# Transposes of merged weights, values and normed tiles: from TensorE through PSUM to DMA from SBUF to SBUF

**Profiler page.** How to read it: one execution, slowest core, us unless ns; L and a number is a source line. 1 busy time by engine, 2 the same in 40 slices (tenths; PEclk the granted TensorE clock), 3 DMA queues, 4 the chain that set the end, 5 groups by cost and what they waited for, 6 DMA issues and landing times.

```text
span 4677.8 us, 65511 instructions; the slowest of 8 cores (4663.3 to 4677.8 us)
## 1 busy us (share of the span) xinstructions
PE 4406.6 (94%) x21952; PEld 2012.8 (43%) x21952; DVE 2732.7 (58%) x2758; ACT 2884.3 (62%) x2978; POOL 798.2 (17%) x363
## 2 busy tenths in 40 slices
PE   2899998999999999999999999999999999999999
PEld 2444443444444444444444444444444444434444
DVE  5677761566666666666666666666666666682111
ACT  6544441677777777777777777777777777790000
POOL 1455551100100000010010100001001010003331
PEclk6999999999999999999999999999999999999999
DMA  6454445332233223223223323322322332225552
GB/s 190 144 166 164 148 164 161 116 113 100 96 112 110 101 101 112 99 96 119 103 101 106 107 96 101 119 101 101 113 100 96 108 113 92 82 89 200 190 188 117
DMA packets 186442, 565.27 MB, mean 121 GB/s; under 512 B 55888, under 2 KB 88656, under 8 KB 158800
## 3 DMA queue, kind: packets, MB, share of 16 engines
q1 hardware_dynamic: 175328, 527.50, 33.2%
q10 hardware_dynamic: 10800, 33.58, 1.8%
HBM read 451.99 MB, written 109.05 MB: 120 GB/s over the span
## 4 chain that ended last, share of the span: by engine, by line
PE 75%; DVE 12%; issue 5%; ACT 5%; DMA 1%; SPq 0%; POOL 0%; DVEq 0%; ACTq 0%; POOLq 0%
PE pj L561 25%; PE psA L606 16%; PE avb L623 16%; PE psA L681 9%; DVE rec L878 9%; PE psA L524 3%; ACT pT L1085 2%; DVE st L705 2%; PE mc L505 2%; PE mc L572 2%; ACT abf L971 1%; PE mc L512 1%; DVE tf L778 1%; DMA xc<-s_xn 1%; PE mc L633 1%
## 5 line engine op out<-in xcount | busy, mean ns | idle before, releaser
L1085 ACT ACTIVATE pT<-psA,negc 128x1024 bf16<-128x1024 f32 x2048 | 2257.5, 1117 | 866.9 <-PE psA L606 861.7
L561 PE MATMUL pj<-xc,WT 128*128 128x512 bf16 x6144 | 1646.7, 380 | 21.8 <-DMA xc<-s_xn 20.7
L606 PE MATMUL psA<-qT,kT 128*128 128x512 bf16 x4096 | 1220.8, 380 | 4.4 <-ACT pT L1085 4.2
L623 PE MATMUL avb<-pT,vh 128*128 128x512 bf16 x4096 | 1198.7, 379 | 0.4 <-ACT pT L1085 0.4
L561 PEld LDWEIGHTS pj<-xc,WT 128*128 128x128 bf16 x6144 | 601.2, 98 | 747.9 <-issue 26.8
L859 DVE TENSOR_TENSOR tre<-pT 128x4096 bf16<-128x4096 bf16 x256 | 585.4, 2287 | 104.8 <-ACT pT L1085 104.8
L878 DVE RECIPROCAL rec<-mc 128x512 f32<-128x512 f32 x128 | 429.8, 3358 | 332.8 <-PE mc L633 332.8
L623 PEld LDWEIGHTS avb<-pT,vh 128*128 128x128 bf16 x4096 | 399.4, 98 | 487.4 <-issue 8.9
L606 PEld LDWEIGHTS psA<-qT,kT 128*128 128x128 bf16 x4096 | 363.6, 98 | 432.5 <-issue 109.4
L791 DVE TENSOR_TENSOR wbf<-mc,wst 128x512 bf16<-128x512 f32 x232 | 160.4, 691 | 564.6 <-PE mc L505 564.6
L421 POOL TENSOR_TENSOR sq<-qT 128x512 bf16<-128x512 bf16 x128 | 133.0, 1039 | 2036.6 <-ACT qT L1048 2036.6
(11 more groups left out here) (102 smaller groups left out, 2558.1 us busy)
## 6 DMA issues: line engine op xcount, KB each, us to landing
xc<-s_xn SPq DMA_DIRECT2D x128, 2048.0 KB, 8.1
xr<-x SPq DMA_DIRECT2D x32, 1024.0 KB, 7.1
s_r<-xr SPq DMA_DIRECT2D x32, 1024.0 KB, 3.9
rr<-s_r SPq DMA_DIRECT2D x32, 1024.0 KB, 5.2
out<-rr ACTq DMA_DIRECT2D x32, 1024.0 KB, 4.0
wst<-wq SPq DMA_DIRECT2D x16, 1024.0 KB, 5.4
s_xn<-xnT SPq DMA_DIRECT2D x32, 512.0 KB, 6.2
wst<-wk SPq DMA_DIRECT2D x16, 1024.0 KB, 5.5
```

The source lines that it names most:

```text
L561: ins = pe.matmul(pj[G % 2].ap(), WT[p][h % 2][:, ic * 128:(ic + 1) * 128], xv[:, :, ic, :], start=(ic == 0), stop=(ic == NCH - 1), skip_g ...
L606: ins = pe.matmul(psA[U % 2][:, j * 512:(j + 1) * 512], kT[h % 2][:, kt * 128:(kt + 1) * 128], qT[h % 2][:, qc * 512:(qc + 1) * 512], star ...
L623: ins = pe.matmul(avb.ap(), vh[h % 2][:, kt * 128:(kt + 1) * 128], pT[HF % 3][:, (kt % 16) * 512:(kt % 16 + 1) * 512], start=(kt == 0), st ...
L1085: act.activation(pT[HF % 3][:, (U % 8) * 1024:(U % 8 + 1) * 1024], psA[U % 2].ap(), AF.Exp, bias=negc[h % 2][:, 2:3]).then_inc(S("exd"), 1)
```

**Timings so far.**

| | before |
|---|---|
| time, median of 3 runs | 4702.71 us (4679.17 to 4796.72) |
| the profiled execution: time, span of its slowest core | 4679.7 us, 4677.8 us |
| TensorE matmul busy | 4406.6 us (94%) |
| VectorE busy | 2732.7 us (58%) |
| ScalarE busy | 2884.3 us (62%) |
| GpSimd busy | 798.2 us (17%) |
| mean DMA rate | 121 GB/s, the SyncE queue's packets 33.2% of 16 engines' span |
| granted TensorE clock, mean of a core | 0.983 to 0.996 |
| chain that ended last | PE 75%, DVE 12%, issue 5%, ACT 5%, DMA 1% |

**Task.**

```python
xn = layernorm(x)
q, k, v = (lora_linear(xn, W, b, Bm, Am) for each of q, k, v)   # x W^T + b + 0.5 (x B^T) A^T
attn = softmax(q k^T * 128 ** -0.5)                             # per head
a = lora_linear(attn v, Wo, bo, Bo, Ao)
s = sign(layernorm(xn) * gamma + beta)
f = (s @ sign(fw - rowmean(fw))^T + fb) * alpha
out = x + a + f
```

**Change tried.** The sixteen 128 x 128 blocks of a merged weight block and of a normed tile, and the four of a chunk of values, are transposed by one `dma_start_transpose` each, issued by SyncE, from the tile straight into its destination in SBUF. The transposing matmuls and the copies out of PSUM go. A weight block now takes four small steps, two in a round, where it took six, three in a round. Its load (`wst`) is issued by SyncE just after the transposition of the block before; it used to be issued right after the last sum of the block before, ahead of its transposition. TensorE and VectorE wait for the completion of the DMA (`ld_wt`, `ld_v0`, `ld_v1`, `ld_xt`) where they waited for the copies.

```diff
@@ SyncE @@
+            def turn_w(j):
+                m, row = w_block(j)
+                sp.wait_ge(S("mce"), mcn["w", 4 * j + 3] + 1)
+                if j >= 6:
+                    if m == 3:
+                        sp.wait_ge(S("pjm"), 3 * NQC * (min(row, 14) + 1))
+                    else:
+                        sp.wait_ge(S("st_wo"), 16 * (row - 1))
+                sp.dma_start_transpose(w_target(j).ap().rearrange("p (c n) -> p c n", n=128),
+                                       wbf.ap()).then_inc(S("ld_wt"), 16)
+            def load_w(j):
+                m, row = w_block(j)
+                sp.dma_start(wst.ap(), (wq_d, wk_d, wv_d, wo_d)[m].ap()[row * 128:(row + 1) * 128, :]).then_inc(
+                    S("ld_w"), 16)
+            def turn_x(t):
+                sp.wait_ge(S("xnb"), t + 1)
+                if t >= 1:
+                    sp.wait_ge(S("st_xn"), 16 * t)
+                sp.dma_start_transpose(xnT.ap().rearrange("p (c n) -> p c n", n=128), xnbf.ap()).then_inc(
+                    S("ld_xt"), 16)
+            def store_x(t):
+                sp.wait_ge(S("ld_xt"), 16 * (t + 1))
+                sp.dma_start(s_xn.ap()[t], xnT.ap()).then_inc(S("st_xn"), 16)
...
+                store_x(t)
                 if t + 1 < NT:
-                    sp.wait_ge(S("tevX"), 2 * (t + 2))
-                    sp.dma_start(s_xn.ap()[t + 1], xnT.ap()).then_inc(S("st_xn"), 16)
+                    turn_x(t + 1)
+                if t in (3, 5, 7, 9, 11, 13):
+                    turn_w((t - 3) // 2)
+                    load_w((t - 1) // 2)
...
+            def turn_v(C):
+                sp.wait_ge(S("pje"), 3 * C + 3)
+                h = C // NQC
+                c0 = (C % NQC) * 512
+                sp.dma_start_transpose(vh[h % 2][:, c0:c0 + 512].rearrange("p (c n) -> p c n", n=128),
+                                       vTs[C % 2].ap()).then_inc(S(f"ld_v{C % 2}"), 16)
...
-                    if ws and qc % 2 == 1 and ws[0] // 6 + 1 < NB:
-                        m, row = w_block(ws[0] // 6 + 1)
-                        sp.wait_ge(S("mce"), mcn["w", ws[0]] + 1)
-                        sp.dma_start(wst.ap(), ...).then_inc(S("ld_w"), 16)
+                    if QC > 0 and C - 1 < H * NQC:
+                        turn_v(C - 1)
...   # the store of the round before (s_o) stands here, as it did
+                    if ws and qc % 2 == 1:
+                        j = ws[1] // 4
+                        turn_w(j)
+                        if j + 1 < NB:
+                            load_w(j + 1)
@@ TensorE @@
-            def transposes_x(t): ...
             def transposes_a(t):
                 pe.wait_ge(S("sgn"), t + 1)
-                pe.wait_ge(S("tevX"), 2 * t + 1)
...
-                j, k = divmod(e, 6)
+                j, k = divmod(e, 4)
...
-                    for i in range(8):
-                        ic = (k - 4) * 8 + i
-                        ins = pe.transpose(pt[:, i * 128:(i + 1) * 128], wbf[:, ic * 128:(ic + 1) * 128], ident.ap())
...
                         if C % NQC == 0:
-                            pe.wait_ge(S("mce"), mcn["w", w_last(2, h)] + 1)
+                            pe.wait_ge(S("ld_wt"), 16 * (w_block_of(2, h) + 1))
...
-            def v_rows(C): ...
@@ VectorE @@
-            def evict_x(t): ...
             def w_evict(e, bank):
-                j, k = divmod(e, 6)
+                j, k = divmod(e, 4)
+                dve.wait_ge(S("mcm"), mcn["w", e] + 1)
+                if k == 0:
+                    dve.wait_ge(S("ld_w"), 16 * (j + 1))
+                    if j:
+                        dve.wait_ge(S("ld_wt"), 16 * j)
+                cols = slice(k * 512, (k + 1) * 512)
+                dve.tensor_tensor(wbf[:, cols], bank.ap(), wst[:, cols], ALU.add).then_inc(S("mce"), 1)
-            def v_evict(C): ...
@@ ScalarE, norm_x and the eviction of the values @@
-                    act.wait_ge(S("trX"), 2 * t)
+                    act.wait_ge(S("ld_xt"), 16 * t)
...
-                        act.wait_ge(S("mcm"), mcn["vt", C - 2] + 1)
+                        act.wait_ge(S(f"ld_v{C % 2}"), 16 * (C // 2))
```

More of the change, by code:

```diff
@@ L169, in mc_next @@
         mcn[key] = len(mcn)
-    for e in range(36):
+    for e in range(24):
         mc_next(("w", e))
     for c in range(NQC):
-        if c:
-            mc_next(("vt", c - 1))
         mc_next(("nq", c))
         mc_next(("nk", c))
-    mc_next(("vt", NQC - 1))
     def w_events(h, qc):
-        n = 24 if h < 14 else 12 if h == 14 else 0
-        return [36 + 24 * h + i for i in range(3 * qc, 3 * qc + 3) if i < n]
+        n = 16 if h < 14 else 8 if h == 14 else 0
+        return [24 + 16 * h + i for i in range(2 * qc, 2 * qc + 2) if i < n]
     for h in range(H):
@@ L191, in build_nc @@
                 mc_next(("w", ws[0]))
[L192 to L196, removed]
             if QC > 0:
@@ L201, in build_nc @@
             if ws:
-                mc_next(("w", ws[2]))
+                mc_next(("w", ws[1]))
             if C < H * NQC:
@@ L221, in w_target, with w_block_of @@
         return WT[0][0] if j == 62 else WT[1][0] if j == 63 else WT[0][row % 2]
-    def w_last(m, h):
-        j = 3 * h + m if h < 2 else 6 + 4 * (h - 2) + 1 + m
-        return 6 * j + 5
+    def w_block_of(m, h):
+        return 3 * h + m if h < 2 else 6 + 4 * (h - 2) + 1 + m
     LAST = H * NQC - 1
@@ L265, in _ @@
             sp.dma_start(wst.ap(), wq_d.ap()[0:128, :]).then_inc(S("ld_w"), 16)
-            wj = 1
+            def turn_w(j):
[21 more added lines that the diff above has]
+                sp.dma_start(s_xn.ap()[t], xnT.ap()).then_inc(S("st_xn"), 16)
+            turn_x(0)
             for t in range(NT):
@@ L276, in _ @@
                         S(f"ldx{(t + 3) % 4}"), 16)
-                if t == 0:
-                    sp.wait_ge(S("tevX"), 2)
-                    sp.dma_start(s_xn.ap()[0], xnT.ap()).then_inc(S("st_xn"), 16)
+                store_x(t)
                 if t + 1 < NT:
-                    sp.wait_ge(S("tevX"), 2 * (t + 2))
-                    sp.dma_start(s_xn.ap()[t + 1], xnT.ap()).then_inc(S("st_xn"), 16)
[L284 to L289, removed]
+                    turn_x(t + 1)
+                if t in (3, 5, 7, 9, 11, 13):
+                    turn_w((t - 3) // 2)
+                    load_w((t - 1) // 2)
                 if t in (24, 25):
@@ L294, in _ @@
                                  s_xn.ap()[4 * c:4 * c + 4].rearrange("t p n -> p t n")).then_inc(S(f"ld_xc{c}"), 16)
-            assert wj == 6
             sp.wait_ge(S("res"), 2 * NT)
@@ L298, in _ @@
                 S(f"st_r{(NT - 1) % 4}"), 16)
-            sp.wait_ge(S("mce"), mcn["w", 33] + 1)
-            sp.dma_start(wst.ap(), wo_d.ap()[0:128, :]).then_inc(S("ld_w"), 16)
             sp.wait_ge(S("st_xn"), 16 * NT)
@@ L303, in _ @@
                 sp.wait_ge(S(f"st_r{s}"), 16 * (NT // 4))
+            def turn_v(C):
[4 more added lines that the diff above has]
+                                       vTs[C % 2].ap()).then_inc(S(f"ld_v{C % 2}"), 16)
             for c in range(2, NQC):
+                turn_v(c - 2)
                 sp.wait_ge(S("pjm"), 3 * (c - 1))
@@ L309, in _ @@
                              s_xn.ap()[4 * c:4 * c + 4].rearrange("t p n -> p t n")).then_inc(S(f"ld_xc{c % 2}"), 16)
+            turn_v(NQC - 2)
+            turn_v(NQC - 1)
             sp.dma_start(cst.ap(), bo_d.ap()[0:1, :].to_broadcast([128, D])).then_inc(S("ld_cst"), 16)
@@ L334, in _ @@
                     ws = w_events(h, qc)
-                    if ws and qc % 2 == 1 and ws[0] // 6 + 1 < NB:
-                        m, row = w_block(ws[0] // 6 + 1)
-                        sp.wait_ge(S("mce"), mcn["w", ws[0]] + 1)
-                        sp.dma_start(wst.ap(), (wq_d, wk_d, wv_d, wo_d)[m].ap()[row * 128:(row + 1) * 128, :]).then_inc(
-                            S("ld_w"), 16)
+                    if QC > 0 and C - 1 < H * NQC:
+                        turn_v(C - 1)
                     if h == H - 1 and qc == 0:
@@ L344, in _ @@
                         sp.wait_ge(S("st_wo"), 16 * H)
-                        sp.wait_ge(S("mce"), mcn["w", 6 * NB - 1] + 1)
+                        sp.wait_ge(S("ld_wt"), 16 * NB)
                         sp.dma_start(woT.ap(), s_wo.ap()).then_inc(S("ld_wo"), 16)
@@ L351, in _ @@
                                      ostg[P % 2].ap()).then_inc(S(f"st_o{P % 2}"), 16)
-                    for e in ws:
-                        j, k = divmod(e, 6)
-                        if w_block(j)[0] == 3 and k == 5:
-                            o = w_block(j)[1]
-                            sp.wait_ge(S("mce"), mcn["w", e] + 1)
+                    if ws and qc % 2 == 1:
[3 more added lines that the diff above has]
+                            load_w(j + 1)
+                        m, o = w_block(j)
+                        if m == 3:
+                            sp.wait_ge(S("ld_wt"), 16 * (j + 1))
                             sp.dma_start(
```

(48 more changed lines are left out.)

**After the run.** Slower: a run takes 1.8% more time than it did.

| | before | after |
|---|---|---|
| time, median of 4 runs | 4690.94 us (4676.63 to 4796.72) | 4770.88 us (4764.68 to 4907.9) |
| ratio, 95% interval | 1 | 1.0176 (1.0125 to 1.0228) |
| span of the profiled execution, slowest core | 4677.8 us | 4769.5 us |
| start to first sign matmul | 141.2 us | 150.1 us |
| first to last sign matmul (first stage) | 570.0 us | 727.5 us |

A forecast was written before the change was run, and what follows sets the result against it. TensorE's own instructions were taken to set the second stage's pace; 80 us less for transposing matmuls and 45 us more at changes of heads made about 35 us faster, 4670 us, range 4590 to 4900 us.

The forecast's parts named there:

- the first stage was put at nothing: First stage: the sign chain through ScalarE and GpSimd takes over from TensorE as the limit, so no gain was counted.
- the wait there would be absorbed: Second stage: next block's load lands at 2141 us, wanted at 2137.9; VectorE idled 4.0 us beforehand, so nothing counted.
- The transposition's price: Transposing DMA of 512 KB: estimated at 8 us, from a plain DMA of that size landing after 6.2 us.
- The stall of 3 us at each of 14 changes of heads: Second stage: the weight's transposition ends some 3 us late and TensorE waits in order, about 45 us more in all.
- The strongest way to the other side: Transposition of 12 us or more: head changes cost 100 us, some 57 blocks 170 us; kernel ends near 4890 us.
- The gain from the transposing matmuls in the rounds: Second stage: transposing matmuls leave TensorE, 0.7 us a round over some 115 rounds, about 80 us less.

**Why the prediction was wrong.**

The forecast was about 35 us faster; the kernel became 91.7 us slower. The main cause of the measured outcome: the first stage, from its first to its last sign matmul, took 727.5 us instead of 570.0, mostly because ScalarE waited in program order (142.5 us in all) for the transposition of a normed tile that it had handed to SyncE's queue. With a second buffer for that tile, and nothing else changed, the first stage took 632.1 us, and the kernel fell from 4769.5 to 4662.0 us.

- **The step that failed: the first stage was put at nothing.** The prediction held that there the sign chain, which leads from the normed tile through ScalarE and GpSimd to the signs that TensorE multiplies, takes over from TensorE. The stage measured 157.5 us more. The prediction priced only the transposing matmuls that go, and not what the transposition newly waits for. Before, it was 16 matmuls between two products, and `xnbf` came free at their end. After, it stands on SyncE behind a store of 3.84 us and one of 7.23 us, lands 4.24 us after its issue, and ScalarE waits for it ahead of the copies of the signs that TensorE needs. With the normed tiles alone put back on TensorE the kernel took 4652.0 us; with them alone put on the DMA, in the kernel before, it took 4777.3 us. So about 107 to 116 us of the first stage are theirs. The later start of the stage, 150.1 us instead of 141.2, went as well with the second buffer (138.5 us).

- **A second part that was looked for only in the second stage: the load of the next weight block behind the transposition.** The prediction found that the wait there would be absorbed, which the second stage bears out. In the first stage the same order cost 41.7 us with the normed tiles on TensorE: VectorE waited 11.75 us for the load (`wst`) at a change of blocks, where before the two transposing steps, now removed, stood while it landed. With the two buffers for the normed tile in place, a tile without weight sums after each block took the first stage from 632.1 to 574.1 us and the kernel to 4604.7 us.

- **The transposition's price was too high.** 8 us was taken for 512 KB; it measured 4.3 us (median of 64). The stall of 3 us at each of 14 changes of heads, 45 us in the sum, did not come: at the change of heads that was read, the transposition lands about 0.8 us ahead of the round that needs it, and TensorE waited nowhere in the second stage for a transposed weight. The strongest way to the other side, at 12 us or more for a transposition, did not happen either; the kernel became slower by another road. That its time lies inside the stated range of 4590 to 4900 us is luck: the upper end stood for that slow transposition and not for the first stage.

- **The gain from the transposing matmuls in the rounds was right, but not all of the second stage is that gain.** 80 us were expected. From the first score matmul to the last projection matmul the kernel before took 3276.9 us and the changed one 3211.3 us, 65.6 us less, with a loss in it that was not foreseen: in the first round TensorE waited 29.8 us for a chunk of `s_xn` instead of 16.3, since its load now comes later on SyncE. Without these 13.5 us the rounds gained about 79 us; one of them went from about 27.2 to 26.5 us. Another 9.6 us of the stage's 75.2 lie ahead of the first scores; with the normed tiles alone put on the DMA 7.9 us went there as well, so they cannot all be put down to the matmuls.

- **More load on the DMA engines was not the cause.** The transpositions bring the packets under 512 B from 55,888 to 325,200, and the share of the SyncE queue's packets from 33.2% to 40.9% of 16 engines' span; with all of them in place the kernel ran at 0.9876 of the time before (span 4604.7 us) once the two waits were gone, and its first stage took 574.1 us against 570.0.

- The Trainium skill, "DMA: Bandwidth & Descriptors", section "Rules for kernel authors", says to issue a DMA early, do the computing meanwhile, and wait on its semaphore late. The runs agree: with a second buffer for the normed tile, ScalarE waits for the same transpositions one tile later, and this took 107.5 us off the kernel.

**What to carry to other kernels.**

Moving a step from an engine to a DMA queue frees the engine, but it also lengthens the life of the step's source and destination buffers by all that stands ahead of it in the queue. Count for each such buffer who waits for it in program order and when the DMA lands, in every stage where the step occurs; where that is later than before, give the buffer on which an engine waits a twin first. Here the twin of the source took 107.5 us off, and that of the destination 27.7 us. And look at what the removed instructions had been hiding: here a load landed under them.

**What was not expected of the hardware.**

A transposing DMA from SBUF to SBUF of 512 KB landed in 4.2 to 4.3 us, faster than the plain store of the same size to DRAM here (6.8 us). But a chunk of a quarter of that size took 5.6 us, where it was issued 3.2 us after a load of 2 MB that lands in 8.3 us, and a normed tile took 8.72 us just behind a load of 1 MB and a store of 512 KB: here the transfers just ahead counted for more than the size. SyncE itself was mostly held by such an issue for 1.2 to 2.5 us, and with a load and a store just ahead, in the kernel with two buffers for the transposed tile, mostly for 6.4 to 7.8 us, where a plain load or store mostly took 0.3 to 0.6 us.

TensorE's granted clock was 0.89 of full speed between 150 and 860 us after, a mean of its two levels, where it had been 0.99 between 150 and 700 us before; TensorE stood idle there in gaps of up to 12.7 us, waiting for the copies of the signs. One sign matmul rose from 382 to 406 ns in the mean. The clock did not set the stage's time: with the twin buffer, a tile took the old 18.0 us at a granted clock of 0.95 (480 to 740 us), and with both waits gone the clock of the stage was 0.96.
